# Feed-forward front: the last feature becomes a constant that carries the biases, and float32 products become sums of bf16 halves

## The diff under test

The normalised x sums to zero over its features, so its last feature is minus the sum of the others. The last column of `W_x` and `W_fx` is subtracted from the others, the last feature of x is set to 1, and the biases take the place of the last column; the two bias products (`LBP` for the logits, `BFX` for the tokens) and what prepares them (`RT`, `R`) are gone, and the sum of `sw` comes out as the last column of `T`. x, the folded weight, `sw` and `UU` are kept as a bf16 high half and a bf16 low half. Logits, `T` and the last product are three bf16 products each, and the transposes of x and `sw` are two bf16 ones. The high halves are made on ScalarE, the low half of `sw` on GpSimd, the others on VectorE. `Tn`, its transposes and those of `sw` come one batch later than before, so the front has 40 steps; GpSimd gets steps of the front too. `UU` now comes in turn from two banks, the high half of all 128 partitions on ScalarE and then the low half on VectorE, where before each engine made 64 partitions.

The diff, cut to its core:

```diff
...
+                wx, wc = (a[:, :].rearrange("p (h d) -> p h d", d=P) for a in (WxR, WxC))
+                dve.tensor_tensor(wc[:, :, 0:P - 1], wx[:, :, 0:P - 1],
+                                  wx[:, :, P - 1].unsqueeze(2).broadcast_to([64, HF, P - 1]), ALU.subtract)
+                dve.tensor_copy(wc[:, :, P - 1], bxc[:, :])
+                dve.drain().then_inc(s_wx, 1)
...
+                dve.tensor_copy(WXh[:, :], WXS[:, :])
+                dve.drain()
+                dve.tensor_tensor(WXl[:, :], WXS[:, :], WXh[:, :], ALU.subtract)
...
+                dve.tensor_tensor(WfxT[0:P - 1, :], WfxT[0:P - 1, :], WfL[0:P - 1, :], ALU.subtract)
...
+        psx = PS[:, 4, 0:P].bitcast(BF16)
+        psm = PS[0:8, 4, 2 * P:2 * P + P // 2].bitcast(BF16)
+        psw = PS[:, 7, :].bitcast(BF16)
...
                     if p == 0 and j < GB:
-                        pe.wait_ge(s_xn, b + 1)
-                        wait(pe, s_mT, b)
-                        pe.transpose(PS[:, 4, 0:P], xn[:, j % 2, 0:P], IDF[:, :]).then_inc(s_tr, 1)
-                    if p == 1:
-                        if j < GB:
-                            pe.wait_ge(s_xnT, b + 1)
-                            wait(pe, s_E, b)
-                            pe.matmul(PS[:, 5, :], xnT[:, :], WXS[:, :], start=True, stop=False)
-                            pe.matmul(PS[:, 5, :], ONB[:, :], LBP[:, :], start=False, stop=True).then_inc(s_lg, 1)
-                        if j >= 1:
-                            wait(pe, s_sw, b)
-                            wait(pe, s_Tn, b - 1)
-                            wait(pe, s_TT, b - 1)
+                        pe.wait_ge(s_xl, b + 1)
+                        wait(pe, s_xnT, b)
+                        for i in range(2):
+                            last = pe.transpose(psx[:, i * P:(i + 1) * P], xhl[:, j % 4, i, :], IDB[:, :])
+                        last.then_inc(s_tr, 1)
+                    if p == 1 and j < GB:
+                        pe.wait_ge(s_xnT, b + 1)
+                        wait(pe, s_E, b)
+                        pe.matmul(PS[:, 5, :], xnT[:, 0:P], WXh[:, :], start=True, stop=False)
+                        pe.matmul(PS[:, 5, :], xnT[:, 0:P], WXl[:, :], start=False, stop=False)
+                        pe.matmul(PS[:, 5, :], xnT[:, P:], WXh[:, :], start=False, stop=True).then_inc(s_lg, 1)
+                    if p == 0 and 2 <= j < GB + 2:
+                        i = (j - 2) % 2
+                        wait(pe, s_TT, b - 2)
+                        for a in range(2):
                             for c in range(KC):
-                                o = PS[:, 6, c * 129:(c + 1) * 129] if c < 3 else PS[:, 4, 256:256 + 129]
-                                last = pe.matmul(o, sw[:, (j - 1) % 2, c * P:(c + 1) * P], xn[:, (j - 1) % 2, :],
-                                                 start=True, stop=True)
-                            last.then_inc(s_T, 1)
-                            for c in range(KC):
-                                last = pe.transpose(PS[:, 7, c * P:(c + 1) * P], sw[:, (j - 1) % 2, c * P:(c + 1) * P],
-                                                    IDF[:, :])
-                            last.then_inc(s_swt, 1)
+                                last = pe.transpose(psw[:, a * DI + c * P:a * DI + (c + 1) * P],
+                                                    swb[:, i, a, c * P:(c + 1) * P], IDB[:, :])
+                        last.then_inc(s_swt, 1)
                     if p == 2 and j < GB:
                         pe.wait_ge(s_nm, b + 1)
-                        wait(pe, s_Tn, b)
-                        pe.transpose(PS[0:8, 4, 0:P // 2].bitcast(BF16), nm[:, :], IDB[:, :]).then_inc(s_mt, 1)
+                        wait(pe, s_mT, b)
+                        pe.transpose(psm, nm[:, :], IDB[:, :]).then_inc(s_mt, 1)
+                    if p == 2 and 2 <= j < GB + 2:
+                        pe.wait_ge(s_Tn, b - 1)
+                        pe.wait_ge(s_swT, b - 1)
+                        for c in range(KC):
+                            last = pe.transpose(PS[:, 7, c * P:(c + 1) * P], Tn[:, c * P:(c + 1) * P], IDF[:, :])
+                        last.then_inc(s_Tt, 1)
                     if p == 3:
-                        if j >= 1:
-                            wait(pe, s_Tn, b)
-                            wait(pe, s_swT, b)
-                            for c in range(KC):
-                                last = pe.transpose(PS[:, 7, c * P:(c + 1) * P], Tn[:, c * P:(c + 1) * P], IDF[:, :])
-                            last.then_inc(s_Tt, 1)
                         if j < GB:
                             pe.wait_ge(s_mT, b + 1)
                             pe.matmul(PS[:, 5, :], mT[:, :], SELH[:, :], start=False, stop=True,
                                       skip_group_check=True).then_inc(s_lm, 1)
+                        if 1 <= j < GB + 1:
+                            i, x = (j - 1) % 2, (j - 1) % 4
+                            pe.wait_ge(s_swl, b)
+                            wait(pe, s_Tn, b - 1)
+                            for c in range(KC):
+                                q = slice(c * P, (c + 1) * P)
+                                pe.matmul(PS[:, 6, q], swb[:, i, 0, q], xhl[:, x, 0, :], start=True, stop=False)
+                                pe.matmul(PS[:, 6, q], swb[:, i, 0, q], xhl[:, x, 1, :], start=False, stop=False)
+                                last = pe.matmul(PS[:, 6, q], swb[:, i, 1, q], xhl[:, x, 0, :], start=False, stop=True)
+                            last.then_inc(s_T, 1)
...
-                    pe.transpose(PS[0:32, 2, 0:64], RT[0:64, :], IDF[0:64, 0:64])
-                    pe.transpose(PS[0:32, 3, 0:64], RT[64:128, :], IDF[64:128, 64:128]).then_inc(s_rt, 1)
...
+                    for c in range(KC):
                         for h2 in range(2):
                             h = 2 * c + h2
-                            pe.matmul(PS[64 * h2:64 * h2 + 64, c, :], WfxT[:, h * 64:h * 64 + 64],
-                                      TT[:, :, h * G:(h + 1) * G], start=True, stop=False)
-
-                    def bias(c):
-                        pe.matmul(PS[:, c, :], BFX[:, c * P:(c + 1) * P], R[:, :], start=False,
-                                  stop=True).then_inc(s_st, 1)
-                    tokens(0)
-                    tokens(1)
-                    pe.wait_ge(s_R, g + 1)
-                    bias(0)
-                    bias(1)
-                    point()
-                    for c in (2, 3):
-                        tokens(c)
-                        bias(c)
-                    point()
+                            last = pe.matmul(PS[64 * h2:64 * h2 + 64, c, :], WfxT[:, h * 64:h * 64 + 64],
+                                             TT[:, :, h * G:(h + 1) * G], start=True, stop=True)
+                        last.then_inc(s_st, 1)
+                        if c % 2:
+                            point()
...
+                            wait(pe, s_UV, b - 1)
...
+                                    last = pe.matmul(PS[q, j % 2, c * P:(c + 1) * P], otT[q, c, j * G:(j + 1) * G],
...
-                            pe.wait_ge(s_UU, b + 1)
...
-                                last = pe.matmul(o, swT[:, par, j - 1, c * P:(c + 1) * P],
-                                                 UU[:, (j - 1) % 2, c * P:(c + 1) * P], start=False, stop=(c == KC - 1))
+                                q = slice(c * P, (c + 1) * P)
+                                sh, sl = swT[:, par, j - 1, q], swT[:, par, j - 1, DI + c * P:DI + (c + 1) * P]
+                                uh, ul = UU[:, (j - 1) % 2, 0, q], UU[:, (j - 1) % 2, 1, q]
+                                pe.matmul(o, sh, uh, start=False, stop=False)
+                                pe.matmul(o, sh, ul, start=False, stop=False)
+                                last = pe.matmul(o, sl, uh, start=False, stop=(c == KC - 1))
...
-                    normalise(C, dve, xn[:, j % 2, 0:P], b).then_inc(s_xn, 1)
+                    wait(dve, s_xh, b - 1)
+                    dve.tensor_scalar(xn[:, j % 2, 0:P - 1], C["X"][:, ds(b * P, P - 1)], C["MU"][:, ds(b, 1)],
+                                      C["RS"][:, ds(b, 1)], ALU.subtract, ALU.mult).then_inc(s_xn, 1)
+
+                def norm_low(g, j):
+                    b = g * GB + j
+                    dve.wait_ge(s_xh, b + 1)
+                    dve.tensor_tensor(xhl[:, j % 4, 1, :], xn[:, j % 2, :], xhl[:, j % 4, 0, :],
+                                      ALU.subtract).then_inc(s_xl, 1)
...
+                        if 1 <= j < GB + 1:
+                            dve.wait_ge(s_E, b)
+                            dve.tensor_reduce(Z[:, :], E[:, :].rearrange("p (h g) -> p h g", g=G), AX.X, ALU.add)
                             dve.drain()
                             dve.reciprocal(rZ[:, :], Z[:, :])
                             dve.drain()
-                            wait(dve, s_swt, b - 2)
...
+                        if 2 <= j < GB + 2:
```

(154 more changed lines are left out.)

102 lines of the change are left out of this document (28 added, 74 removed).

## What the kernel has to compute

```
fx = (x @ W_fx.T + b_fx).reshape(B, N, H, P)            # H = 8 heads, P = 64
xm = (x @ W_x.T + b_x).reshape(B, N, H, P)
sw = softmax((xm @ W_slice.T + b_slice) / temp)          # 64 slices a head
snorm = sw.sum(over tokens)
st = einsum('bhnc,bhng->bhgc', fx, sw) / (snorm + 1e-05)[..., None]
ot = _hydra(st, ...)      # in-projection, convolution, two scans, gate, norm, out-projection
out = einsum('bhgc,bhng->bhnc', ot, sw) -> (B, N, 512)
x = x + out @ out_w.T + out_b
```

## The kernel as it stood

| | |
|---|---|
| measured time, median of 3 runs | 2035.12 us (2031.92 to 2037.44) |
| time of the profiled execution | 2033.31 us |
| its span in the trace | 2031.5 us |
| mean granted TensorE clock, share of full | 0.861 |
| busy over the span: PE, weight load, DVE, ACT, POOL | 73%, 51%, 58%, 39%, 34% |
| from 600 to 700 us: PE, DVE, ACT, POOL busy | 91.90, 69.73, 37.23, 22.14 us of 100 |
| from 600 to 700 us: granted clock | 1.00 |

### Its profile

How to read it: one execution, slowest core, us unless ns; L and a number is a source line. 1 busy time by engine, 2 the same in 40 slices (tenths; PEclk the granted TensorE clock), 3 DMA queues, 4 the chain that set the end, 5 groups by cost and what they waited for, 6 DMA issues and landing times. The chain is left out here.

```text
span 2031.5 us, 43262 instructions
## 1 busy us (share of the span) xinstructions
PE 1476.2 (73%) x14133; PEld 1030.4 (51%) x14134; DVE 1183.8 (58%) x2967; ACT 799.1 (39%) x1733; POOL 698.2 (34%) x821
## 2 busy tenths in 40 slices
PE   4578746989989899898998989866840000799980
PEld 3466624455564555655555556445830000699980
DVE  6478754574856747557475574536862110577774
ACT  3467622333433334334343343324731110567660
POOL 0378720040210402204012040302815666477770
PEclk9699957999999999999999999987655555899995
DMA  4490020000000000000000000011001111444438
GB/s 112 58 131 1 6 87 0 1 2 1 2 1 1 2 3 1 1 1 2 3 1 1 1 2 1 1 40 64 1 0 34 42 43 43 118 138 138 142 106 248
DMA packets 106070, 80.32 MB, mean 40 GB/s; under 512 B 11115, under 2 KB 100791, under 8 KB 105285
## 3 DMA queue, kind: packets, MB, share of 16 engines
q1 hardware_dynamic: 88772, 57.31, 12.3%
q0 software_dynamic: 8704, 16.93, 2.4%
q10 hardware_dynamic: 8448, 4.20, 0.7%
HBM read 33.55 MB, written 31.74 MB: 32 GB/s over the span
## 5 line engine op out<-in xcount | busy, mean ns | idle before, releaser
L1256 POOL TENSOR_TENSOR t_b_Rf<-t_b_dtA,t_b_LTM 128x512 f32<-128x512 f32 x32 | 33.4, 1043 | 707.4 <-DVEq L1180 707.4
L1986 POOL DMA_INDIRECT moe_outs<-t_f_yo,t_f_XR x144 | 172.1, 1195 | 78.3 <-issue 57.7
L1895 PE MATMUL PS<-t_IDB,t_f_XR 128*128 128x128 bf16 x288 | 28.2, 221 | 219.3 <-DMA t_f_XR<-moe_rows 218.6
L1833 POOL DMA_INDIRECT moe_rows<-t_d_XR,t_d_pos x128 | 126.0, 984 | 73.9 <-issue 69.9
L1895 PEld LDWEIGHTS PS<-t_IDB,t_f_XR 128*128 128x128 bf16 x288 | 19.4, 99 | 220.5 <-DMA t_f_XR<-moe_rows 220.5
L1910 PE MATMUL PS<-t_f_xT,t_d_wall 128*128 128x256 bf16 x432 | 118.7, 275 | 1.7 <-issue 1.6
L1911 PE MATMUL PS<-t_f_xT,t_d_wall 128*128 128x256 bf16 x432 | 118.3, 274 | 0.0
L1912 PE MATMUL PS<-t_f_xT,t_d_wall 128*128 128x256 bf16 x432 | 118.2, 274 | 0.0
L878 PE MATMUL PS<-t_b_sth,t_b_winh 128*128 128x512 bf16 x288 | 109.4, 380 | 0.0
L879 PE MATMUL PS<-t_b_stl,t_b_winh 128*128 128x512 bf16 x288 | 109.1, 379 | 0.0
L880 PE MATMUL PS<-t_b_sth,t_b_winl 128*128 128x512 bf16 x288 | 109.1, 379 | 0.0
(11 more groups left out here) (383 smaller groups left out, 4603.1 us busy)
## 6 DMA issues: line engine op xcount, KB each, us to landing
t_f_wt<-t_d_wall SPq DMA_DIRECT2D x72, 192.0 KB, 2.3
moe_rows<-t_a_fill SPq DMA_DIRECT2D x1, 9360.0 KB, 75.9
t_f_XR<-moe_rows SPq DMA_DIRECT2D x72, 130.0 KB, 2.3
t_g_y<-moe_outs SPq DMA_DIRECT2D x32, 256.0 KB, 6.0
t_X<-in_x SPq DMA_DIRECT2D x8, 512.0 KB, 7.4
out_x<-t_X ACTq DMA_DIRECT2D x16, 256.0 KB, 6.0
t_d_w<-in_dw SPq DMA_DIRECT2D x1, 3072.0 KB, 13.5
t_b_WinT<-in_bWin SPq DMA_DIRECT2D x1, 2336.0 KB, 8.2
```

The costliest lines, as they stand in the source:

```text
L1833: pool.indirect_dma_start(XS, bass.IndirectOffsetOnAxis(pos[:, k, b:b + 1], 0), XR[:, r, k, j, :], None, bounds_check=NT2 * TT2 - 1, oob_i ...
L1986: pool.indirect_dma_start(YS, bass.IndirectOffsetOnAxis(XR[:, r, j, P:P + 1].bitcast(I32), 0), yo[:, r, j, :], None, bounds_check=2 * C["B ...
```

## Timing with the edit

Change in run time: -2.9%.

| | before | changed |
|---|---|---|
| median | 2036.28 us (4 runs, 2031.92 to 2038.72) | 1975.22 us (4 runs, 1968.09 to 1988.38) |
| ratio | | 0.971, 95% interval 0.9655 to 0.9765 |
| span of the profiled execution | 2031.5 us | 1975.3 us |
| PE, weight load, DVE, ACT, POOL busy | 1476.2, 1030.4, 1183.8, 799.1, 698.2 us | 1392.9, 982.2, 1161.2, 877.0, 762.8 us |
| mean granted clock | 0.861 | 0.853 |

The account below looks back on a forecast made before the run. PE was taken to bound the kernel from about 400 to 1350 us. Savings of 51 us over 64 batches and 34 us of token bias made about 85 us, 65 of them kept: forecast 1970 us, range 1932 to 2018.

Parts of the forecast that it names:

- What the engine sheds: PE work over the whole kernel: about 51 us over 64 batches plus 34 us of token bias, about 85 us less.
- The logits: Per batch on PE: two more bf16 products of 0.22 us replace the float32 product of 0.86 us, saving 0.42 us.
- Twelve bf16 products of 128 columns: Sums T on PE: 0.89 us a batch becomes twelve products at about 0.06 us each, 0.7 us, saving 0.2.
- The transposes of sw: Per batch on PE: eight bf16 transposes cost about 0.46 us where four float32 ones took 0.43.
- The bias: Token bias products on PE: 4.3 us a group goes away, 34 us over 8 groups.
- What of it arrives: Whole kernel: not all the PE time shed shortens the run; 65 us of the 85 are kept.
- The first front: The first front, which nothing overlaps, has a longer chain and takes some 10 us more.
- The scan part: PE already waits there on VectorE's chain for Tn, 28.5 of 600 us; VectorE stays nearly full, so not all arrives.
- ScalarE was only priced by its busy time: ScalarE gets some 1.3 us a batch more and stays under half busy.
- The strongest way to slower: T waits for GpSimd's low half: PE stands 1.5 us a batch more, 96 us, giving 2046 us; slower by over 0.3%: 0.06.

## Review

### Why the prediction was right, and where it was right for wrong reasons

**The main cause.** The kernel takes 61 us less (1975.22 against 2036.28 us) because the matmul engine has less to do, 1392.9 us busy against 1476.2, in the stage that it bounds: the projections. There it is busy 41.9 of 42.7 us a group before and 35.1 of 36.3 changed, and the eight groups together take 47.8 us less. Another 14.2 us come from the first group's front, for another reason (below), and 15.8 us are lost to a new wait.

How far this is shown: with the float32 bias products of the tokens put back alone, each group's projections took 40.8 us instead of 36.3 at full clock, 36 us over eight groups. The whole kernel then took 2038.14 us against 1977.92 on the same chip, 60 us more, so that only 36 of the 60 are the work; in the trace some 20 more go with a lower clock in three of the groups. With the bf16 logits put alone into the kernel before, the projections fell by 1.2 us a group at full clock, from 42.8 to 41.6. These two make 5.7 of the 6.4 us by which the projections fell at full clock; the share of T was not tested by itself.

**What the engine sheds, forecast 85 us, busy time down by 83: right.** The logits fell from 1.08 to 0.65 us a batch. Twelve bf16 products of 128 columns start 0.055 us apart, where one was priced at 0.06. The transposes of sw cost what they had. The bias was priced at 4.3 us a group and measured 4.5.

**What of it arrives, forecast 65 us, measured 61: right in sum, wrong in its parts.** Three steps failed and cancelled each other, so that the closeness of the sum is luck.

*The first front.* It was expected some 10 us longer, for its longer chain. It became 14.2 us shorter, 57.2 against 71.4. These rows follow one batch from its logits to those of the next, before (8.57 us) and changed (6.49):

```profile
299.07 2.07 PE L833 MATMUL PS<-t_b_WXS,t_b_xnT 128*128 128x512 f32 x2 [1.01 <-ACT t_b_xnT L1303]
...
301.61 0.69 DVE L1078 TENSOR_REDUCE t_b_nm<-PS 128x8 bf16<-128x512 f32 x1 [1.47 <-PE PS L834]
...
305.18 0.22 PE L851 MATMUL PS<-t_IDB,t_b_nm 128*8 128x128 bf16 x1 [1.04 <-DVEq L1098]
...
307.64 1.71 PE L833 MATMUL PS<-t_b_WXS,t_b_xnT 128*128 128x512 f32 x2 [1.07 <-ACT t_b_xnT L1303]
```

```profile
295.56 0.64 PE L839 MATMUL PS<-t_b_WXh,t_b_xnT 128*128 128x512 bf16 x1
...
297.08 0.69 DVE L1093 TENSOR_REDUCE t_b_nm<-PS 128x8 bf16<-128x512 f32 x1 [0.29 <-PE PS L841]
...
297.83 0.27 PE L853 MATMUL PS<-t_IDB,t_b_nm 128*8 128x128 bf16 x1 [0.79 <-DVE t_b_nm L1093]
...
302.05 0.63 PE L839 MATMUL PS<-t_b_WXh,t_b_xnT 128*128 128x512 bf16 x1
```

Before, the transpose of the maxima stood 2.9 us after them, behind the products of T, the transposes of sw and VectorE's normalised sums. In the changed kernel the sums come a batch later, and the transpose follows after 0.06 us. That is 2.8 us a batch, and 1.8 us of it go back on the longer way from there to the next logits (2.5 and 4.2 us). The logits give the other 1.0 us: from their start to the maxima it takes 1.5 us instead of 2.5. The front runs with gaps, at a mean clock of 0.65 to 0.67, most of it at the lower of the two levels (1.2 of 2.4 GHz), so 0.43 us of logits work counts there for 1.0. With the logits changed alone the front took 67.1 us and the wait of 2.9 us stayed, so the logits are worth 4.3 of the 14.2 us. The step had added the new links to the chain and overlooked that the move of the sums takes a longer one out of it.

*The scan part.* It was expected to gain less, because VectorE is nearly full there; it gained nothing (382.1 and 382.7 us over eight groups), and for another reason. The loop is a chain: scan products, then matmul work of the front, then the transposes that VectorE waits for, then VectorE's scaling and decay product, then the next scan products. The change took the sums T and the transposes of sw out of the stretch where the matmul engine waits for VectorE and put them into the one where VectorE waits for it. The wait of 44.3 us for the normalised sums became one of 41.3 us for the decay product. With T and these transposes moved behind the logits of the next batch that wait fell to 6.1 us, the scan part from 383.7 to 357.5 us, and the kernel from 1977.92 to 1965.32 us. VectorE was nearly as busy there (35.8 of 45.7 us in the third group, against 36.9 of 47.5 changed), so being full was not what kept the gain. The order is one half of the answer and the clock the other: at a granted clock of 0.96 to 0.97 the scan part took 48.6 to 48.9 us before, 47.2 to 47.5 changed and 45.7 to 45.9 with T moved, so at one clock the change did gain 1.4 us a group, of the 3 that the better order gives.

*A new wait that was not foreseen.* The forecast had no term for it. The stage between convolution and scan grew from 5.1 to 7.5 us a group at full clock, 15.8 us in all. The transposes of sw share a PSUM bank with those of Tn, now come before the copy that frees it, and that copy is behind a table load of 1.28 us on ScalarE, so the matmul engine stands 2.22 us. ScalarE was only priced by its busy time, which stayed low (44%).

**The strongest way to slower, GpSimd's low half of the weights holding up the sums: it did not occur.** With the subtraction cut from 512 to 8 columns the kernel took 1972.78 us against 1977.92, and the waits stayed. In the scan part its 1.15 us a batch fits into the two steps between the weights and the sums. In the first front it does cost: with the short subtraction that stage took 52.3 us, against 57.2 and 54.6.

**The clock is part of the result.** The changed kernel's scan part ran at 0.88 to 0.96 in the seven groups that carry a front, before at 0.93 to 1.00. That took back the 1.4 us a group that it had gained. That shedding matmul work can cost this was seen by itself: in the kernel before, with the logits alone cut from 1.08 to 0.65 us a batch, the time rose by 0.75% (2047.73 us; scan part of most groups at 0.84 to 0.87, 53 us instead of 47 to 51), and with as much matmul work put back, to no other purpose, it was 2034.18 us, with the scan part back at 0.93 to 1.00. The mean clocks of ten executions each were 0.837 to 0.850 with less work and 0.854 to 0.861 with the work put back. What it is in the run of work and waits that lowers the clock is not shown.

Slow products stand behind stops in the traces: 0.50 for 15 us after the stop of 3 us in the kernel with the logits changed alone, and 0.57 from 628.4 to 632 us in the changed kernel, with the scan's first products, after the new stop of 2.22 us. The Trainium skill's "TensorE: Matmul & The Clock Gate", HAM oscillation, tells of a kernel whose matmul engine waits between bursts of matmuls, drops to half its clock and starts the next burst slow. The trace agrees for the stop of 3 us here; but the kernel before was back at full clock within 10 us after a like stop.

### What to carry to other kernels

Price a change stage by stage: what an engine sheds is gained only where it ends the stage's chain, and it counts for more where the granted clock stands at half. When work is moved within a software pipeline, ask which wait leaves the chain with it, on which side of the loop's chain it lands, and which buffer its new place has to wait for; here the first took 10 us off the first front, the second cost half of what the scan part could gain, and the third cost 16 us. Where an engine waits once a step, less work for it can lower its clock, so read the clock of the stretch before crediting or blaming the work.

### What the runs showed of the hardware that was not expected

- The same instructions took 40.8 us at a granted clock of 1.00 and 49.9 at 0.79, in the same execution (the projections with the bias products put back). After a stop of about 3 us the return to full clock took under 10 us in one kernel and over 15 in another, with PE fully busy in both.
- More products of no use came with a higher clock and a shorter time: 0.858 and 2034.18 us with five a batch, against 0.838 and 2047.73 with three, on two chips.
- VectorE's normalisation took 0.34 us alone and 1.30 us beside GpSimd's subtraction (starts 290.86 and 290.93 in the changed kernel). With the subtraction cut to 8 columns it took 0.34 or 0.35 us in all eight batches of the first front:

```profile
285.70 0.34 DVE L1054 TENSOR_SCALAR t_b_xn<-t_X,t_MU,t_RS 128x127 f32<-128x127 f32 x1
...
290.86 1.30 DVE L1054 TENSOR_SCALAR t_b_xn<-t_X,t_MU,t_RS 128x127 f32<-128x127 f32 x1
290.93 1.15 POOL L1256 TENSOR_TENSOR t_b_swb<-t_b_sw,t_b_swb 128x512 bf16<-128x512 f32 x1 [30.06 <-ACT t_b_swb L1339]
```

By the Trainium skill's "GPSIMD Engine Reference", Specifications, the two share their SBUF interfaces, and contend when VectorE runs in a 2-port mode or reads two SBUF inputs. The longer time beside GpSimd fits that; which mode this operation ran in, no trace shows.
